# Attention matmuls whose stationary is 128 columns wide in place of 121

## What was changed

The stationaries of all bf16 matmuls are read 128 columns wide: of a head's keys or queries the 121 columns and the seven that follow them (those of the next sequence or head, or zeros behind the last), of the identity all 128, and of the negated maxima a broadcast over 128. The products then write 128 partitions of PSUM, of which partitions 121 to 127 are not read. The moving operands keep their 121 (or 484) columns. The stacks get seven columns more, zeroed once, and the DMAs into them fill the first H * C columns, as before.

```diff
-        q_stack, k_stack = ([sb(f"{n}{i}", H * C, BF16) for i in range(2)] for n in ("q_stack", "k_stack"))
+        q_stack, k_stack = ([sb(f"{n}{i}", H * C + D - T, BF16) for i in range(2)] for n in ("q_stack", "k_stack"))
...
+        def head_wide(stack, h, b, rows):
+
+            return stack[0:rows, h * C + b * T:h * C + b * T + D]
...
-                              sp.dma_start(stack[par][i:STACK:len(PAIRS), :],
+                              sp.dma_start(stack[par][i:STACK:len(PAIRS), 0:H * C],
...
-                    m = pe.matmul(psum[0:T, h // HG, (h % HG) * T:(h % HG + 1) * T], head(q_stack[par], h, b, n),
+                    m = pe.matmul(psum[:, h // HG, (h % HG) * T:(h % HG + 1) * T], head_wide(q_stack[par], h, b, n),
                                   head(k_stack[par], h, b, n), start=h % HG == 0 or not mla, stop=True,
                                   skip_group_check=True)
                 if mla:
                     for half in range(2):
-                        m = pe.matmul(psum[0:T, half, 0:C], ident_b[0:T, 0:T],
+                        m = pe.matmul(psum[:, half, 0:C], ident_b[0:T, :],
                                       causal_b[0:T, 0:T].rearrange("p (o k) -> p o k", o=1).to_broadcast([T, HG, T]),
...
-                    at = psum[0:T, 2 + half, 0:C]
+                    at = psum[:, 2 + half, 0:C]
                     pe.wait_ge(freed.sem, freed.at(q, step))
                     for h in range(HG):
-                        pe.matmul(at[:, h * T:(h + 1) * T], head(k_stack[par], half * HG + h, b, n),
+                        pe.matmul(at[:, h * T:(h + 1) * T], head_wide(k_stack[par], half * HG + h, b, n),
                                   head(q_stack[par], half * HG + h, b, n), start=h == 0, stop=True,
                                   skip_group_check=True)
                     if mla:
-                        pe.matmul(at, ident_b[0:T, 0:T],
+                        pe.matmul(at, ident_b[0:T, :],
...
                         m = pe.matmul(at[:, h * T:(h + 1) * T],
-                                      neg_max[b % 2][0:T, half * HG + h:half * HG + h + 1].to_broadcast([T, T]),
+                                      neg_max[b % 2][0:T, half * HG + h:half * HG + h + 1].to_broadcast([T, D]),
                                       ident_b[0:T, 0:T], start=False, stop=True, skip_group_check=True)
...
+            for t_ in (*q_stack, *k_stack):
+                dve.memset(t_[:, H * C:], 0.0)
```

More of the change, by code:

```diff
@@ L368, in stack_rotary @@
                         if pair[0] == part:
-                            sp.dma_start(q_stack[0][STACK + i:STACK_R:len(PAIRS), :],
+                            sp.dma_start(q_stack[0][STACK + i:STACK_R:len(PAIRS), 0:H * C],
                                          r_part[part][0:ROPE, :]).then_inc(rotary_in.sem, 16)
@@ L951, in stack_k @@
                     if pair[1] == part:
-                        act.dma_start(k_stack[par][i:STACK:len(PAIRS), :],
+                        act.dma_start(k_stack[par][i:STACK:len(PAIRS), 0:H * C],
                                       k_part[par][part][:, :]).then_inc(k_in[par].sem, 16)
@@ L960, in stack_rotary_k @@
                     if pair[1] == part:
-                        act.dma_start(k_stack[0][STACK + i:STACK_R:len(PAIRS), :],
+                        act.dma_start(k_stack[0][STACK + i:STACK_R:len(PAIRS), 0:H * C],
                                       r_part[part][HP:HP + ROPE, :]).then_inc(first_rotary_k, 16)
@@ L1497, in rotary_k @@
                         if pair[1] == part:
-                            pool.dma_start(k_stack[0][STACK + i:STACK_R:len(PAIRS), :],
+                            pool.dma_start(k_stack[0][STACK + i:STACK_R:len(PAIRS), 0:H * C],
                                            r_part[part][HP:HP + ROPE, :]).then_inc(later_rotary_k, 16)
```

## The computation

```python
# causal layer (once)
scores = jnp.einsum('bhqd,bhkd->bhqk', q, k) * scale
scores = jnp.where(mask, scores, jnp.finfo(scores.dtype).min)
attn = jax.nn.softmax(scores, axis=-1)
out = jnp.einsum('bhqk,bhkd->bhqd', attn, v)
...
# each of the eight experts
attn = jax.nn.softmax(jnp.einsum('bhqd,bhkd->bhqk', q * scale, k), axis=-1)
ctx = jnp.einsum('bhqk,bhkd->bhqd', attn, v).transpose(0, 2, 1, 3).reshape(b, s, d)
ctx = ctx @ Wo.T + bo
x = _layernorm(x + ctx, g1, be1)
h = jax.nn.gelu(x @ W1.T + bf1, approximate=False)
h = jax.nn.gelu(h @ W2.T + bf2, approximate=False)
return _layernorm(x + h, g2, be2)
```

## Baseline

| | |
|---|---|
| time, median of 2 runs | 911.9 us (910.6 to 913.2) |
| the profiled execution | 910.37 us |
| its span, slowest of 8 cores | 907.9 us (905.7 to 908.0) |
| granted TensorE clock, mean | 0.988 to 0.990 |
| PE busy | 868.2 us, 96% |
| PEld (weight load) busy | 620.2 us, 68% |
| DVE / ACT / POOL busy | 60% / 58% / 34% |
| chain of waits, PE's share | 85% |

### Profiler output for the unedited kernel

The page is one execution under the profiler, slowest core; times in us unless marked ns, Lnnn a source line. Parts: engine busy times, 40 slices in busy tenths (PEclk is TensorE's granted clock), DMA queues, the critical chain, the costliest instruction groups (busy, mean ns, idle before and its releaser), DMA issues.

```text
span 907.9 us, 25499 instructions; the slowest of 8 cores (905.7 to 908.0 us)
## 1 busy us (share of the span) xinstructions
PE 868.2 (96%) x10112; PEld 620.2 (68%) x10112; DVE 544.4 (60%) x1625; ACT 527.9 (58%) x958; POOL 304.2 (34%) x373
## 2 busy tenths in 40 slices
PE   7997888999999999999999999999999999999995
PEld 3444767887885558887875568887865578888552
DVE  3444325875563687875635688766536768566366
ACT  2431236776645567766654667676455676765542
POOL 0001014554510244553501345554301445451111
PEclk9999898999999999999999999999999999999998
DMA  5793323443310043433300224342200333431000
GB/s 148 187 283 112 74 66 91 111 111 91 102 43 1 23 109 79 112 91 105 104 2 1 80 64 120 86 125 77 73 1 17 88 93 92 122 97 40 1 0 11
DMA packets 71471, 73.37 MB, mean 81 GB/s; under 512 B 8970, under 2 KB 68330, under 8 KB 71098
## 3 DMA queue, kind: packets, MB, share of 16 engines
q1 hardware_dynamic: 68366, 69.75, 28.4%
q10 hardware_dynamic: 2124, 1.72, 0.8%
q0 software_dynamic: 864, 0.29, 0.2%
HBM read 16.45 MB, written 0.99 MB: 19 GB/s over the span
## 4 chain that ended last, share of the span: by engine, by line
PE 85%; DVE 7%; ACT 2%; DMA 2%; issue 2%; ACTq 1%; POOL 0%; SPq 0%; DVEq 0%
PE psum L503 14%; PE psum L758 12%; PE psum L814 11%; PE psum L455 7%; PE psum L531 7%; PE psum L472 7%; PE psum L482 6%; PE psum L413 5%; PE psum L512 4%; PE psum L544 3%; PE psum L518 2%; DVE neg_max L1159 2%; PE psum L526 2%; PE psum L578 2%; DVE st L1134 1%
## 5 line engine op out<-in xcount | busy, mean ns | idle before, releaser
L856 ACT ACTIVATE probs<-psum 121x484 f32<-121x484 f32 x288 | 151.8, 576 | 87.7 <-PE psum L482 86.9
L1159 DVE TENSOR_REDUCE neg_max<-psum 121x8 bf16<-121x968 f32 x144 | 167.5, 1163 | 53.7 <-PE psum L455 38.5
L1477 POOL TENSOR_TENSOR rstd<-veps,minus_half 121x4 f32<-121x4 f32 x64 | 64.7, 1010 | 256.0 <-DVE veps L1143 256.0
L1069 ACT ACTIVATE h1T<-psum,ecols 128x484 f32<-128x484 f32 x128 | 84.2, 666 | 87.0 <-PE psum L758 82.6
L814 PE MATMUL psum<-h1T,w 128*128 128x484 f32 x256 | 123.6, 569 | 0.0
L758 PE MATMUL psum<-x1T,w 128*128 128x484 f32 x256 | 123.4, 571 | 0.0
L472 PE MATMUL psum<-q_stack,k_stack 96*121 96x121 bf16 (+1 forms) x1152 | 113.0, 221 | 0.0
L482 PE MATMUL psum<-ident_b,neg_max 121*121 121x121 bf16 x1152 | 112.0, 220 | 0.8 <-DVE neg_max L1159 0.8
L455 PEld LDWEIGHTS psum<-k_stack,q_stack 96*121 96x121 bf16 (+1 forms) x1152 | 82.2, 137 | 37.6 <-issue 24.0
L455 PE MATMUL psum<-k_stack,q_stack 96*121 96x121 bf16 (+1 forms) x1152 | 91.2, 223 | 11.6 <-DVE neg_max L1159 6.8
L482 PEld LDWEIGHTS psum<-ident_b,neg_max 121*121 121x121 bf16 x1152 | 90.5, 136 | 3.3 <-DVE neg_max L1159 1.1
(11 more groups left out here) (144 smaller groups left out, 1368.4 us busy)
## 6 DMA issues: line engine op xcount, KB each, us to landing
q_stack<-q_part SPq DMA_DIRECT2D x216, 121.0 KB, 2.4
k_stack<-k_part SPq DMA_DIRECT2D x204, 121.0 KB, 2.4
x1T<-in_x SPq DMA_DIRECT2D x15, 468.8 KB, 5.7
w<-in_w SPq DMA_DIRECT2D x2, 2048.0 KB, 16.7
k_stack<-k_part ACTq DMA_DIRECT2D x12, 121.0 KB, 3.4
out<-acc SPq DMA_DIRECT2D x3, 242.0 KB
wo<-in_wo SPq DMA_DIRECT2D x1, 512.0 KB, 7.3
bo_rows<-in_bo_rows SPq DMA_DIRECT2D x1, 512.0 KB, 8.6
```

The costliest lines, as they stand in the source:

```text
L856: act.activation(probs[b % 2][0:T, half * C:(half + 1) * C], psum[0:T, 2 + half, 0:C], ACT.Exp, scale=MLA_SCALE if unit == 0 else EXP_SCAL ...
L1069: act.activation(h1T[:, c * C:(c + 1) * C], bank(c), ACT.Gelu, bias=ecol(f"bf1_{c}", e)).then_inc(gelu1_done.sem, 1)
L1159: dve.tensor_reduce(neg_max[b % 2][0:T, :].rearrange("p (a h) -> p a h", a=2), psum[0:T, 0:2, 0:C].rearrange("p a (h k) -> p a h k", h=HG) ...
L1477: pool.tensor_tensor(dst[0:T, 0:m], src[0:T, 0:m], minus_half[0:T, 0:m], ALU.pow).then_inc(rstd_sig.sem, 1)
```

## Timing with the edit

The kernel now needs 0.8% less time.

The kernel takes 904.3 us where it took 911.8 us: the ratio is 0.992, with a 95% interval of 0.991 to 0.993. That is 7.5 us, 0.8%, clear of noise and within 2%.

A forecast was written before the change was run, and what follows sets the result against it. It took TensorE's pace over 3456 bf16 matmuls as the bound, set by the stream: 50.4 + 6 = 56 ns. With an even chance of a fast load gaining a few microseconds, it forecast 908 us, between 896 and 918.

The forecast's parts named there:

- TensorE is the limit: Where the change acts, TensorE is busy for 96% of the span and waits 5.5 us in all for the row maxima.
- little can be gained: A faster load in the 3456 bf16 matmuls could take away at most 5.4 ns each, 18.7 us, giving 893 us.
- the load hid behind the stream: In the bf16 matmuls the stream of 121 columns sets the pace, 56 ns; the load hides with 3 ns to spare.
- the 6 ns: Overhead of a stream beyond its columns, from fp32 records with 128 moving columns: 59.5 ns a pass against 53.3 ns.
- seven columns more would not show: Seven more stationary columns add 2.9 ns to a bf16 load, 56 ns against 55.8: nothing or a few tenths show.
- strongest way to slower: The bf16 load binds after all and 2.9 ns show in full on 3456 matmuls: 10 us, 922 us; slower by over 2%: 0.05.
- the gain of a fast load: A fast load at 128 bf16 columns, even chance, gains a few microseconds at entries of groups, where loads aren't hidden.

## Review

### Why the prediction was right, and where its reasons were wrong

**The cause of the gain.** A bf16 stationary of exactly 128 columns is loaded in a faster way. In the kernel before, the plain load of 121 columns set the pace of the small bf16 matmuls: 56.2 ns apart, and still 56.2 ns when the moving operand was cut from 121 to 64 columns. With the wide stationary the load drops behind the stream of 121 moving columns, and the pace is the stream's: 53.9 ns, and 30.1 ns when the stream was cut to 64. With the stationary read 127 columns wide nothing of the gain is left: load records of 139 ns in place of 98, matmuls 58.7 ns apart, and the cores' spans about 6 us above those of the kernel before. The Trainium skill (TensorE: Matmul & The Clock Gate, weight-path perf modes) states that the fast weight load is on when the number of weights is 128 and the type isn't fp32; the jump between 127 and 128 and the unchanged 190 ns of the fp32 loads agree. For what that load brings, the Trainium skill gives about 2x, as measured on trn2, in the same table; here the fast load of 128 kept up with 30 ns a matmul, where a plain one of 121 takes 56.

**The sum.** Six paces fit one rule:

| stationary columns | moving columns | ns a matmul | what it is |
|---|---|---|---|
| 121, plain | 121 | 56.2 | 121 / 2.4 + 5.8 |
| 127, plain | 121 | 58.7 | 127 / 2.4 + 5.8 |
| 121, plain | 64 | 56.2 | 121 / 2.4 + 5.8 |
| 64, plain | 121 | 53.9 | 121 / 2.4 + 3.5 |
| 128, fast | 121 | 53.9 | 121 / 2.4 + 3.5 |
| 128, fast | 64 | 30.1 | 64 / 2.4 + 3.4 |

A plain load of bf16 costs its columns and 5.8 ns, a stream its columns and 3.5 ns; the greater of the two is the pace. So with 121 by 121 the load was ahead by 2.27 ns (56.17 to 53.90), and 3456 matmuls x 2.27 ns is 7.8 us. A step's 24 matmuls fell by 60 ns, of which 24 x 2.27 = 54 ns are pace and 6 ns stand at the entry and the exit of the block; 144 x 60 ns is 8.6 us. Measured are 7.5 us. In a stretch between two feed-forward stages, 36 steps long, 36 x 60 ns = 2.2 us should have come off, and 1.7 us did (136.2 to 134.5 us). Most of the missing 0.5 us is ahead of the blocks: the way into the 36 blocks became 0.35 us longer. Some of that is at steps in which the next scores wait for VectorE to have read the last ones, as here in the kernel after:

```profile
408.11 1.16 DVE L1165 TENSOR_REDUCE neg_max<-psum 121x8 bf16<-121x968 f32 x1
408.41 0.60 PE L507 MATMUL psum<-probs,ones 121*32 121x121 f32 x16
408.94 0.63 PE L522 MATMUL psum<-ident,z_tok 121*128 121x121 f32 x4
409.41 0.59 PE L459 MATMUL psum<-k_stack,q_stack 96*128 96x121 bf16 x8
```

The row maxima end at 409.27 us, and the scores that overwrite what they read start at 409.41, however early the transposes of L522 are done; the 24 such groups of four transposes took 0.60 us on average up to the next scores where they took 0.57 us before.

**Right: TensorE is the limit.** The prediction took every nanosecond of pace as time, since TensorE was busy for 96% of the span and waited only 5.5 us for the maxima. 7.5 of 8.6 us arrived.

**Right: little can be gained.** It bounded the gain by the stream of 121 columns, 50.4 ns, under a pace of 55.8 ns: 18.7 us at most. The stream has an overhead of its own of 3.5 ns, so 2.3 ns were to be had. The forecast was 908 us, within 896 to 918; 904.3 us were measured. That the number fits although the load and the stream were taken the wrong way round is in part luck: at 121 by 121 the two lie within 4% of each other, so whichever is said to bind gives nearly the same time.

**Wrong: that the load hid behind the stream.** The prediction took a load alone at 53 ns, from fp32 records with a moving operand of 8 columns (106 ns for two passes), and the overhead of a stream at 6 ns, from one group of eight fp32 records with 128 moving columns (119 ns each), and said that for bf16 the stream bound with 3 ns to spare. The runs show the load ahead of the stream by 2.3 ns: the overhead of the plain bf16 load is 5.8 ns and that of the stream 3.5 ns. The term that misled was the 6 ns. The group that it was read from has one slow record, of 187 ns; the seven others, and all eight in 28 of the 32 groups of that kind, take 109 ns. By the same halving that is 54.5 ns for a stream of 128, an overhead of 1.2 ns (and records with 484 moving columns, 406 ns each, are 2 x (484 / 2.4 + 1.3) ns). With it the stream of 121 columns comes to 51.6 ns: under the load's 53 ns, and well under the 55.8 ns that were measured. Read so, the rows of the kernel before would have pointed to the load, though not to its full 56.2 ns: in bf16 both overheads are larger than in fp32.

**Wrong, for the same reason: that seven columns more would not show.** With plain loads they would have: six columns more cost 2.5 ns a matmul and about 6 us of the cores' spans. What the prediction called its strongest way to slower, 10 us for 7 columns, was the true course at 127 columns, and the kind of load that comes on at 128 is all that kept the change from it.

**Too low: the gain of a fast load.** It was given an even chance, and "a few microseconds, at the entries of groups". It came on; the entry and the exit of a block gave 6 ns a step, 0.9 us by the sum, and the pace, of which nothing was expected, 7.8 us.

### What to carry to other kernels

Where small bf16 matmuls each load their own stationary, compare columns of the stationary with columns of the moving operand: here the greater one set the pace, and at 121 by 121 the load did. Reading the stationary 128 wide, with PSUM rows that nobody reads, then takes the load out of the pace; 127 wide is worse than 121. Read the price of a stream or a load from many groups: one group with one slow record turned the comparison round here. The gain ends where the stream begins, so at 121 moving columns it is 4% of the pace, and at 64 it was nearly half, 56 to 30 ns. The cores' spans with 64 moving columns went from 905 to 860 us, part of what the pace gave, as the engines behind didn't keep up.

### What the runs showed of the hardware beyond the prediction

- A change of the stationary's width can cost 0.09 us. With bf16 stationaries of 64 columns, the fp32 matmuls ahead of a block took 0.09 us more up to its first matmul than with 121, 127 or 128: 0.96 us in place of 0.87 for eight records. 26 of 36 entries in a stretch had it, and took back more than the shorter loads gave. The kernel before has the same at its own changes: the first matmul with 32 columns starts 149 ns after the last with 121, which are 56 ns apart. Not every change shows it (an fp32 transpose with 64 columns is followed by one with 85 after the usual 103 ns), and what the engine waits for isn't settled; no run separates it.
- The duration of a load's record tells the kind of the load but not its pace: the plain load of 121 has a record of 137 ns and keeps 56 ns, that of 64 has 110 ns, the fast one of 128 has 98 ns and keeps 30 ns or better.
